# Expert weight loads and splits issued earlier, first queries handled half by half, and work banks dealt in another order, in a decoder layer on eight cores

**Profiler page.** One profiled execution on the slowest core, in us unless ns is written; L12 is line 12 of the kernel. 1 busy time (PEld: TensorE's weight loads), 2 busy tenths in 40 slices (PEclk: granted clock), 3 DMA queues, 4 the chain that ended last, 5 costly groups with the idle time before them and its releaser, 6 DMA issues.

```text
span 124.8 us, 2589 instructions; the slowest of 8 cores (123.0 to 124.8 us)
## 1 busy us (share of the span) xinstructions
PE 111.8 (90%) x866; PEld 89.8 (72%) x866; DVE 86.4 (69%) x369; ACT 67.2 (54%) x136; POOL 62.4 (50%) x85
## 2 busy tenths in 40 slices
PE   7997989978789879999989999989974997999991
PEld 2356768968659558678758778667774997899991
DVE  0165747899878979959669687662379698465942
ACT  4006794261576572476786754576363781458810
POOL 8637999355995499873065000188042378400000
PEclk9999999999999999999999999999999999999999
DMA  1899990004499940044310310000400000000202
GB/s 35 229 269 300 314 270 22 0 3 126 125 147 143 159 66 0 7 126 159 94 51 0 119 55 1 0 1 5 168 3 0 0 5 0 0 0 24 66 0 84
DMA packets 8012, 9.91 MB, mean 79 GB/s; under 512 B 1152, under 2 KB 6496, under 8 KB 8000
## 3 DMA queue, kind: packets, MB, share of 16 engines
q1 hardware_dynamic: 7728, 9.49, 31.0%
q10 hardware_dynamic: 272, 0.26, 0.8%
HBM read 6.02 MB, written 0.52 MB: 52 GB/s over the span
## 4 chain that ended last, share of the span: by engine, by line
PE 41%; DVE 23%; issue 13%; DMA 9%; ACT 7%; POOL 5%; SPq 0%; DVEq 0%; POOLq 0%
DVE scores_ps L1046 7%; DMA probs<-in_Wq 6%; PE scores_ps L1417 5%; PE scoresT_ps L1234 5%; PE work_ps L1250 4%; DVE maxima L1046 4%; PE scoresT_ps L1250 4%; DMA raw_experts<-in_w 3%; PE work_ps L1225 3%; PE scoresT_ps L1417 2%; PE work_ps L1417 2%; PE scores_ps L1234 2%; DVE kept L1090 2%; POOL qstack L526 2%; PE pv_ps L1291 2%
## 5 line engine op out<-in xcount | busy, mean ns | idle before, releaser
L1046 DVE CUSTOM_DVE_ANT_0 scores_ps<-scores_ps,maskN 128x256 f32<-128x256 f32 x64 | 25.4, 450 | 5.8 <-issue 5.4
L747 ACT ACTIVATE probs<-scoresT_ps 128x512 f32<-128x512 f32 x32 | 18.8, 596 | 10.8 <-PE scoresT_ps L1455 9.7
L1452 PE MATMUL scoresT_ps<-qstack,kstack 79*128 79x256 f32 (+1 forms) x64 | 17.8, 341 | 0.4 <-ACT probs L747 0.3
L1455 PE MATMUL scoresT_ps<-maskT,ident_b 128*128 128x256 bf16 x64 | 16.9, 284 | 0.0
L1291 PE MATMUL pv_ps<-const-bfloat16-1.0 128*128 128x512 bf16 x46 | 15.1, 448 | 0.8 <-PEq L1558 0.8
L1433 PE MATMUL scores_ps<-kstack,qstack 79*128 79x256 f32 (+1 forms) x64 | 15.3, 322 | 0.3 <-issue 0.3
L495 POOL TENSOR_TENSOR rs<-var,power_c 128x2 f32<-128x2 f32 x6 | 4.2, 701 | 19.1 <-DVE var L912 19.1
L1452 PEld LDWEIGHTS scoresT_ps<-qstack,kstack 79*128 79x128 f32 (+1 forms) x64 | 12.5, 196 | 1.4 <-ACT probs L747 0.8
L1433 PEld LDWEIGHTS scores_ps<-kstack,qstack 79*128 79x128 f32 (+1 forms) x64 | 9.8, 191 | 3.2 <-issue 2.5
L1046 DVE DVE_READ_ACCUMULATOR2_ANT maxima<- 128x1 f32 x64 | 9.0, 140 | 0.0
L1468 PE MATMUL pv_ps<-probs,vals 128*32 128x256 f32 x128 | 8.6, 385 | 0.0
(11 more groups left out here) (299 smaller groups left out, 317.8 us busy)
## 6 DMA issues: line engine op xcount, KB each, us to landing
raw_experts<-in_w SPq DMA_DIRECT2D x4, 512.0 KB, 4.1
kstack<-rope SPq DMA_DIRECT2D x12, 128.0 KB, 4.8
probs<-in_weights SPq DMA_DIRECT2D x5, 256.0 KB, 7.9
qstack<-probs SPq DMA_DIRECT2D x6, 128.0 KB, 4.1
qstack<-rope SPq DMA_DIRECT2D x6, 128.0 KB, 3.2
xr<-in_x SPq DMA_DIRECT2D x2, 256.0 KB, 6.3
vals<-in_ctxT SPq DMA_DIRECT2D x2, 256.0 KB, 8.1
out_dram<-xr SPq DMA_DIRECT2D x4, 128.0 KB, 1.7
```

The source lines that it names most:

```text
L747: a.activation(probs[:, i % NPROBS], scoresT_ps[i % 2][:], ACT.Exp, scale=INV_SQRT_DK).then_inc(probs_ready, 1)
L1046: last = v.tensor_tensor_reduce(ps, ps, maskN[:, t], 1.0, LOWEST, ALU.add, ALU.max, maxima[:, b, t, h:h + 1])
L1452: t_.matmul(scoresT_ps[i % 2][:, t], kstack[0:STACK_END[b], h, t * P:(t + 1) * P], qstack[0:STACK_END[b], b, h, :], start=True, stop=False)
L1455: last = t_.matmul(scoresT_ps[i % 2][:, t], ident_b[:], maskT[:, t], start=False, stop=True)
```

**Starting point.**

| | before |
|---|---|
| time, median of 3 runs | 128.24 us (127.73 to 128.5) |
| the profiled execution's own time | 126.76 us |
| its span, slowest core | 124.8 us (cores 123.0 to 124.8) |
| TensorE (PE) busy | 111.8 us, 90% of the span, 866 matmuls |
| VectorE (DVE) busy | 86.4 us, 69% |
| ScalarE (ACT) busy | 67.2 us, 54% |
| GpSimd (POOL) busy | 62.4 us, 50% |
| granted TensorE clock | 0.998 to 1.000 on every core |

**Task.**

```python
x = x + _L0_attn_ref(_layernorm(x), Wq, Wk, Wv)                   # softmax(q k' / 16) v
x = x + _L0_xattn_ref(_layernorm(x), ctx, ctx, mask, wq, wk, wv, wo)
x = x + _L0_ffn_ref(_layernorm(x), w1, b1, w2, b2, centroids, w_route)
# the last block:
logits = cos_scores + route_scores            # einsum of x with 8 centroids and 8 routes
gates = _top_k_softmax(logits, TOP_K)         # TOP_K = 2
h = jax.nn.gelu(jnp.einsum('bsd,edh->bseh', x, w1) + b1, approximate=False)
expert_out = jnp.einsum('bseh,ehd->bsed', h, w2) + b2
out = jnp.einsum('bse,bsed->bsd', gates, expert_out)
```

**Modification.**

- Loads 1, 2 and 3 of the experts are issued after the maxima of groups 2, 4 and 6 instead of 2, 5 and 7. Rounding of parts 1, 2 and 3 is at steps 18, 25 and 33 instead of 20, 33 and 40, and GpSimd's splits of parts 1 and 2 come earlier in its list. In the second batch's queries, GpSimd turns them before it splits part 0.
- VectorE zeroes the query stack of batch 1 at its start, in GpSimd's place. VectorE takes over the low part of batch 0's gated rows 2.
- The first queries are finished half by half on VectorE, and ScalarE issues one of their three stacking transfers. ScalarE rounds selfV of batch 1 before it exponentiates that batch's self scores.
- Transposes of normalised rows wait for each half of the rows by itself.
- Cross banks are dealt from the second one on, and at step 32 the maxima are transposed and copied ahead of that step's transposed scores and exponentials.

```diff
@@ -110,7 +110,7 @@
         if item[0] not in WARM:
             put(item, BEFORE_BANK[item])
     before = list(uses)
-    n = 0
+    n = 1
     for step in range(STEPS):
         if step in MAX_STEP:
             put(("max", MAX_STEP[step]), CROSS_BANKS[n % len(CROSS_BANKS)])
@@ -281,6 +281,7 @@
         vals_set = sem("vals_set")
         minus_set = sem("minus_set")
         stacks_zeroed = sem("stacks_zeroed")
+        late_zeroed = sem("late_zeroed")
         ident_rounded = sem("ident_rounded")
         mask_made = sem("mask_made")
         alive_spread = sem("alive_spread")
@@ -443,8 +444,13 @@
 
             def stack_queries(b, c):
 
-                sp.wait_ge(stacks_zeroed, 2 + 2 * b + c)
+                if b == 0:
+                    sp.wait_ge(stacks_zeroed, 2 + c)
+                else:
+                    sp.wait_ge(late_zeroed, c + 1)
                 for part, places, made in ((0, (0, 1), q_rounded), (1, (2,), q_split)):
+                    if (b, c, part) == (0, 0, 1):
+                        continue
                     sp.wait_ge(made, C * b + c + 1)
                     for r in places:
                         stack_part(1, b, c, r, queries_parts(b)[0][part][:, c * S:(c + 1) * S], q_stacked[C * b + c])
@@ -465,8 +471,8 @@
                 send_maxima(g)
                 if g in (1, 3):
                     stack_queries(1, g // 2)
-                if g in (2, 5, 7):
-                    load_experts(1 + (2, 5, 7).index(g))
+                if g in (2, 4, 6):
+                    load_experts(1 + (2, 4, 6).index(g))
             for b in range(NB):
                 for t in range(T):
                     copied(sp, f"out{t}", b)
@@ -598,7 +604,7 @@
             root(0, 0)
             pool.wait_ge(loaded["ident"], 16)
             g.tensor_copy(ident_b[:], ident[:]).then_inc(ident_rounded, 1)
-            pool.wait_ge(xn_ready[0], 1)
+            pool.wait_ge(xn_ready[0], T)
             zero_queries(0, 0)
             split_weight(WV_SELF, 1)
             root(0, 1)
@@ -609,7 +615,7 @@
             split_weight(WQ, 3)
             split_weight(WV, 4)
             root(1, 0)
-            pool.wait_ge(xn_ready[0], 2)
+            pool.wait_ge(xn_ready[0], 2 * T)
             mix_keys(0, 0)
             sum_keys(0, 0)
             mix_keys(0, 1)
@@ -628,13 +634,13 @@
             split_keys(1, 1)
             root(1, 1)
             split_weight(WO, 5)
-            for c in range(C):
-                zero_queries(1, c)
+            turn_queries(1)
             split_experts(0)
-            turn_queries(1)
-
+
+            pool.wait_ge(q_split, NB * C)
+            split_experts(1)
+            pool.wait_ge(experts_split, 2)
             pool.wait_ge(b2_rounded, 1)
-            pool.wait_ge(q_split, NB * C)
             low_part(b2s[64:GROWS], b2raw[64:GROWS], b2s[64:GROWS]).then_inc(b2_split, 1)
             pool.wait_ge(b2_split, 1)
             g.memset(gates[:], 0.0).then_inc(vals_set, 1)
@@ -642,15 +648,13 @@
             centroid_norms()
             pool.wait_ge(routes_rounded, 1)
             low_part(cwT[1][:], raw_routes[:], cwT[0][:]).then_inc(routes_split, 1)
-            split_experts(1)
+            split_experts(2)
             root(2, 0)
             inverse_norm(0)
-            split_experts(2)
             split_experts(3)
             for i in (0, 1):
                 low_gated(0, i)
             root(2, 1)
-            low_gated(0, 2)
             inverse_norm(1)
 
 
@@ -696,14 +700,20 @@
                 act.wait_ge(ln_centred, l + 1)
                 act.wait_ge(ln_newton, 3 * n + 3)
                 for t in range(T):
-                    last = a.activation(rows[b][:, t], rows[b][:, t], ACT.Copy, scale=rstd[:, n, t:t + 1])
-                last.then_inc(xn_ready[b], 1)
+                    a.activation(rows[b][:, t], rows[b][:, t], ACT.Copy, scale=rstd[:, n, t:t + 1]).then_inc(xn_ready[b], 1)
 
             def round_queries(b, c):
                 act.wait_ge(q_summed, C * b + c + 1)
                 k = slice(c * S, (c + 1) * S)
                 (hi, lo), (turned, pairs) = queries_parts(b)
                 a.copy(hi[:, k], W(FIRST_QUERIES[c], 0)[:, 0] if b == 0 else turned[:, k]).then_inc(q_rounded, 1)
+
+            def send_first_low_queries():
+
+                act.wait_ge(stacks_zeroed, 2)
+                act.wait_ge(q_split, 1)
+                act.dma_start(qstack[STACK_AT[0] + 2:STACK_AT[0] + QROWS:3, 0, 0:HC].bitcast(F32),
+                              queries_parts(0)[0][1][:, 0:S].bitcast(F32)).then_inc(q_stacked[0], 16)
 
             def copy_values(b):
                 ready(act, "values", b)
@@ -813,11 +823,12 @@
             make_mask()
             round_keys(0, 0)
             round_queries(0, 0)
+            send_first_low_queries()
             round_keys(0, 1)
             round_queries(0, 1)
             copy_mask()
+            round_out("selfV", 1)
             self_softmax(1)
-            round_out("selfV", 1)
             round_out("selfPT", 1)
             round_keys(1, 0)
             copy_values(0)
@@ -839,16 +850,18 @@
             during = {2: [lambda: copy_values(1)], 3: [lambda: scale_rows(1, 1)], 5: [lambda: round_out("x2T", 1)],
                       6: [lambda: round_experts(0)],
                       8: [lambda: round_queries(1, 0)], 11: [lambda: round_queries(1, 1)],
-                      20: [lambda: round_experts(1)], 28: [lambda: round_out("attT", 0)],
+                      18: [lambda: round_experts(1)], 28: [lambda: round_out("attT", 0)],
                       36: [lambda: round_out("x3T", 0)], 37: [lambda: scaled_logits(0)],
                       41: [lambda: gate_exponentials(0)], 42: [lambda: a.preload_act_table(ACT.Gelu)]}
             for step in range(STEPS + 1):
                 for k in range(NGROUPS // 2):
                     if PV_STEP.get(step - 1) == 2 * k + 1:
                         copy_attention(k)
+                if step == HEADS:
+                    round_maxima(MAX_STEP[step])
                 if 0 <= step - LAG < HEADS:
                     softmax(step - LAG)
-                if step in MAX_STEP:
+                if step in MAX_STEP and step < HEADS:
                     round_maxima(MAX_STEP[step])
                 for action in during.get(step, []):
                     action()
@@ -932,9 +945,8 @@
                     return
                 dve.wait_ge(ln_newton, 3 * n + 3)
                 for t in range(T):
-                    last = v.tensor_scalar(rows[b][:, t], xr[:, b, t], mv[:, n, t, 0:1], rstd[:, n, t:t + 1],
-                                           ALU.subtract, ALU.mult)
-                last.then_inc(xn_ready[b], 1)
+                    v.tensor_scalar(rows[b][:, t], xr[:, b, t], mv[:, n, t, 0:1], rstd[:, n, t:t + 1],
+                                    ALU.subtract, ALU.mult).then_inc(xn_ready[b], 1)
 
             def split_out(name, b):
 
@@ -1127,6 +1139,8 @@
                 ready(dve, name, b)
                 taken(v.tensor_tensor(xr[:, b, t], xr[:, b, t], W(name, b)[:, 0], ALU.add), name, b)
 
+            for c in range(C):
+                v.memset(qstack[:, 1, HC * c:HC * c + HC].bitcast(F32), 0.0).then_inc(late_zeroed, 1)
             moments(0, 0)
             normalise(0, 0)
             dve.wait_ge(wqk_rounded, 1)
@@ -1149,14 +1163,14 @@
             split_out("x2T", 0)
             turn_keys(0, 1)
             turned_masks()
-            for c in range(C):
-                pair_first_queries(c)
+            pair_first_queries(0)
             turn_first_queries(0)
             mix_first_queries(0)
+            sum_first_queries(0)
+            pair_first_queries(1)
+            split_first_queries(0)
             turn_first_queries(1)
-            sum_first_queries(0)
             mix_first_queries(1)
-            split_first_queries(0)
             sum_first_queries(1)
             split_first_queries(1)
             self_maximum(1)
@@ -1177,9 +1191,12 @@
             during = {1: [lambda: add_self_attention(1)], 2: [lambda: moments(1, 1)], 3: [lambda: normalise(1, 1)],
                       5: [lambda: split_out("x2T", 1)], 7: [lambda: pair_queries(1)], 18: [centroid_squares],
                       27: [lambda: normalise_attention(0, 0), lambda: normalise_attention(0, 1)],
-                      29: [lambda: split_out("attT", 0)], 31: [lambda: add_attention(0), lambda: moments(2, 0)],
-                      33: [lambda: normalise(2, 0), lambda: round_experts(2)], 36: [lambda: split_out("x3T", 0)],
-                      39: [lambda: gate_logits(0)], 40: [lambda: round_experts(3)], 41: [lambda: gate_weights(0)]}
+                      29: [lambda: split_out("attT", 0)],
+                      31: [lambda: add_attention(0), lambda: moments(2, 0)], 33: [lambda: normalise(2, 0)],
+                      36: [lambda: split_out("x3T", 0)],
+                      39: [lambda: gate_logits(0)], 41: [lambda: gate_weights(0)]}
+            for step, i in ((25, 2), (33, 3)):
```

(13 more changed lines are left out.)

**After the run.** Faster: a run takes 4.1% less time than it did.

| | before | after |
|---|---|---|
| time, median | 128.11 us (127.73 to 128.5, 4 runs) | 122.88 us (122.61 to 123.07, 4 runs) |
| ratio | | 0.959, 95% interval 0.9555 to 0.9626 |
| profiled execution: its time, its span | 126.76 us, 124.8 us | 122.61 us, 120.5 us |

The account below looks back on a forecast made before the run. TensorE was taken to bound the kernel through most of the scores stage, then to idle where the experts begin; 2.3 + 0.6 + 0.3 - 0.3 = 2.9 us took 128.24 to 125.3 us, range 124.0 to 127.3 us.

Parts of the forecast that it names:

- The main cause: Where the experts begin: the last expert load arrives late, VectorE idles 2.21 us, and TensorE idles 2.31 us before the gates' transposes.
- The term of the gates: Transposes of the gates: with experts loaded, rounded and split earlier, about 2.3 us saved, all on TensorE's own list.
- Load and split: Before the gates on VectorE: 2.21 us idle for the load, 0.69 us rounding, gate operation 2.40 us beside GpSimd's split.
- The normalised rows of batch 1: Expert stage: normalising takes 1.62 us beside GpSimd's low part, 0.74 for batch 0; moving that part to VectorE gives 0.6 us.
- The ramp: TensorE waits 0.60 us for ScalarE's copy of the values, whose bank selfO of batch 1 takes; another bank gives 0.3 us.
- Sending the first queries sooner: Before the first scores: brings little, as TensorE is on earlier entries of its list until just before them.
- The loss of 0.3 us: Scores stage: ScalarE at step 18, VectorE at step 25 up to 1 us early; with VectorE's extra work, 0.3 us back.

**Why the prediction came out too small.**

**The main cause was named rightly.** In the kernel before, VectorE computed batch 0's gates behind the last expert load, and TensorE stood idle for them, 1.5 to 2.3 us by core. With the new places of the expert loads, roundings and splits alone, and nothing else of the change, the kernel takes 123.94 us against 127.63: 3.7 of the 5.2 us. Moving nothing but VectorE's rounding of the last part behind the gates, with the load as late as ever, gives 3.4 us (124.26).

**The term of the gates was mis-sized, and that is the step that failed.** The sum put 2.3 us for TensorE's idle before the gates, as if an idle cost its own length; 2.31 us was the longest of eight cores in one execution, their mean is 1.74. Moving that one action gave 3.4 us: 2.2 in the traces, and 1.2 that the gap costs a second time. Behind it, TensorE's granted clock falls on some cores in most executions. In the kernel with all parts but the expert schedule, a core that idled 2.57 us had a clock of 0.54 over 3 us afterwards and got 18 matmuls through, where a core at full clock got 28; from the gates to the last add, the cores that lost the clock took 1.5 us longer than the others. As the time is that of the slowest core of eight, one such core is enough. With seven filler matmuls in the gap of the kernel before, the gates came no earlier, no core was under 0.997, and the median fell from 127.76 to 126.56 us: 1.2 us. By the Trainium skill, "TensorE: Matmul & The Clock Gate", section "What's actually happening", TensorE's clock is gated to the full or the half rate by how busy it has lately been; the trace agrees, with 1.00 before the gap and 0.54 behind it.

**The sign of this stood on the page before.** The profiled execution took 126.76 us and all its cores were at 0.998 or more, while the median was 128.24: the execution that was read was of the rarer kind without the loss, 5 of 26 among those measured later. The forecast took its differences from the first and put them on the second.

**Load and split were not told apart.** The prediction laid the gap to the load's 2.21 us, the rounding and the slowed gate operation together. With the load still late (VectorE idle up to 2.48 us) and only GpSimd's split held back until the gates were made, the gate operation took 0.22 us instead of 2.40, TensorE idled 0.40 us at most, and the kernel took 124.30 us against 127.76, with 0.34 us of that from the banks, dealt anew in the same run. So without the split beside the gates, the late load by itself was nearly covered. By the Trainium skill, "SBUF — State Buffer", section "Who interferes with whom", VectorE and GpSimd share one pair of ports to SBUF, the on-chip working memory, which is held for a whole instruction; an operation of VectorE with two inputs in SBUF contends with a GpSimd instruction that reads SBUF, and one with at most one, outside the two-port modes, does not. The traces agree on both: the gate operation reads SBUF twice and took 2.40 us beside a split of 2.36, and the normalising of the attention, which takes one input from PSUM, where TensorE writes, kept its 0.42 us beside a split of 2.38. The normalising of rows, with one tensor read from SBUF, was slowed as well, 1.62 us instead of 0.74; whether it runs in such a mode no run here tells.

**The normalised rows of batch 1: right in kind, a little too large.** It was said that moving a low part from GpSimd to VectorE's idle would shorten them from 1.62 to 0.74 us and give 0.6 us. The two durations are met. With that low part put back on GpSimd the last add came 0.5 us later and the median was 123.07 us against 122.88, so the term is 0.2 to 0.5 us.

**The ramp, the first steps of the scores stage: the term was right, and a gain beside it was left out.** The new dealing of the banks was to give 0.3 us; alone it gives 0.34. The transposes of x2T of batch 1, which no longer wait for both halves of the rows, start 0.65 us after ScalarE begins to scale them (43.85 to 44.50 us) instead of 1.01 (43.79 to 44.80), and the pairing of the queries is 0.58 us earlier in all; the 0.24 beyond the banks was left out of the sum, and was not isolated. Sending the first queries sooner was said to bring little: the first maximum comes at 36.92 us, 0.17 later than before.

**The loss of 0.3 us did not come, and a gain stood in its place.** ScalarE at step 18 and VectorE at step 25 were to arrive before their expert data. They did not: ScalarE's copy at 61.15 and VectorE's at 68.23 show no idle before them. Instead, step 12 comes 0.92 us sooner, 0.34 more than the 0.58 of the ramp. With the expert schedule alone, where GpSimd turns the second queries before its long split, it comes 0.35 us sooner, and ScalarE's wait for them falls from 1.39 to 0.45 us. With everything but the expert schedule it comes as early as with the whole change; there GpSimd is rid of zeroing the query stack, which by itself was not run. So either group of edits gives this gain, and it counts once.

By the traces of the whole change, then: 0.9 us in the scores stage (0.34 the banks, 0.24 at the pairing, 0.34 at step 12), 2.1 more up to the gates' transposes, and 1.0 behind them, of which the low part has 0.5 at most and the expert schedule alone also gives 0.3. That makes 4.05, and with 1.2 for the clock the measured 5.2. Of the 2.3 us by which the forecast fell short, the clock is about half. Most of the other half is the scores stage, where the sum had 0.3 - 0.3 = 0. The order at step 32 and the halved rows were not taken apart.

**What to carry to other kernels.**

Compare the profiled execution's own time with the median before building a sum on its rows: 1.4 us between them meant a loss the trace did not contain. On TensorE an idle of 2 us beside a full stage is worth more than its length where the clock can fall behind it. Closing it gave 3.4 us here, and filler matmuls in it, which only keep the clock, 1.2. A small operation on the path is best kept clear of a long GpSimd instruction that reads SBUF: moving one rounding, and with it GpSimd's split, behind the gates did nearly as much as the whole new schedule of loads. Two edits that shorten the same wait are counted once: 3.7 us with one group of edits and 1.3 with the rest sum to 5.0 where the whole against the same runs is 4.8, and 0.35 of it was in both.

**What was not expected of the hardware.**

- The clock fell on single cores, behind idle times of 1.54 to 2.57 us. In the profiled execution of the kernel with all of the change but the expert schedule, five cores with such idle times were at 0.986, while one that had idled 1.66 us stayed at 1.000 and one with 1.84 us at 0.997: the length of the idle alone did not decide in these records.
- The times of the kernel before fall into two groups by this: 125.99 to 126.64 us in the 5 executions with no core under 0.997, and 127.42 to 128.29 us in the 21 others.
- A gate operation of 8 elements per partition took 2.40 us, eleven times its 0.22, beside one GpSimd instruction.
